# Convolution taps that read the products in PSUM, with a three-column correction between halves

**Profiler page.** How to read it: one execution, slowest core, us unless ns; L and a number is a source line. 1 busy time by engine, 2 the same in 40 slices (tenths; PEclk the granted TensorE clock), 3 DMA queues, 4 the chain that set the end, 5 groups by cost and what they waited for, 6 DMA issues and landing times. The chain is left out here.

```text
span 3251.6 us, 76240 instructions
## 1 busy us (share of the span) xinstructions
PE 2450.6 (75%) x32395; PEld 1668.1 (51%) x32395; DVE 1878.0 (58%) x3484; ACT 1546.9 (48%) x2675; POOL 1131.2 (35%) x1397
## 2 busy tenths in 40 slices
PE   3688875779668877577966887757795788875888
PEld 2466664326456666422645666642364566664235
DVE  4566554745557664474554766447456566635735
ACT  3465542662445554265245555326425545533642
POOL 2465553100246454310024555440003555544000
PEclk6798887899769887788977888878897689877889
DMA  1000000010000000001000000000100000000010
GB/s 54 2 2 2 3 2 1 1 44 7 8 2 2 2 2 3 1 1 51 1 8 2 2 2 2 2 1 1 51 1 8 2 3 2 2 2 1 1 51 7
DMA packets 35725, 27.85 MB, mean 9 GB/s; under 512 B 5022, under 2 KB 34726, under 8 KB 35366
## 3 DMA queue, kind: packets, MB, share of 16 engines
q1 hardware_dynamic: 35366, 22.75, 2.6%
HBM read 20.65 MB, written 2.10 MB: 7 GB/s over the span
## 5 line engine op out<-in xcount | busy, mean ns | idle before, releaser
L977 DVE SCALAR_TENSOR_TENSOR conv_acc<-conv_in,taps,conv_acc 128x512 f32<-128x512 f32 x576 | 550.4, 956 | 276.0 <-ACT conv_acc L790 262.1
L1569 DVE TENSOR_REDUCE row_max<-max_ps 128x2 f32<-128x1024 f32 x256 | 299.6, 1217 | 79.9 <-PE max_ps L1411 78.9
L1553 ACT ACTIVATE probs<-sT_ps 128x512 f32<-128x512 f32 x512 | 266.2, 612 | 63.1 <-PE sT_ps L1443 63.0
L509 PE MATMUL conv_ps<-hT,w_kqv 128*128 128x259 f32 x768 | 259.1, 468 | 8.7 <-ACT conv_in L784 8.7
L526 PE MATMUL work_ps<-ident,conv_in 128*128 128x128 f32 x768 | 143.4, 318 | 140.5 <-ACT conv_in L805 112.1
L1156 POOL TENSOR_TENSOR kq_ss<-kq_ss,minus_half 128x16 f32<-128x16 f32 x48 | 144.4, 3008 | 246.1 <-DVE kq_ss L988 245.8
L805 ACT ACTIVATE conv_in<-conv_acc 128x512 f32<-128x512 f32 x192 | 120.6, 628 | 205.1 <-DVE conv_acc L977 204.4
L1802 ACT ACTIVATE gate_silu<-gate_ps 128x512 f32<-128x512 f32 x144 | 85.6, 597 | 265.4 <-PE up_ps L1741 265.0
L1443 PE MATMUL sT_ps<-q_T,k_T 64*128 64x512 bf16 x512 | 167.7, 411 | 57.5 <-ACT probs L1553 43.6
L526 PEld LDWEIGHTS work_ps<-ident,conv_in 128*128 128x128 f32 x768 | 100.5, 161 | 183.7 <-ACT conv_in L805 142.2
L509 PEld LDWEIGHTS conv_ps<-hT,w_kqv 128*128 128x128 f32 x768 | 160.7, 230 | 56.1 <-issue 22.0
(11 more groups left out here) (334 smaller groups left out, 5645.3 us busy)
## 6 DMA issues: line engine op xcount, KB each, us to landing
gate_up_w<-in_L_ffn_e_gate SPq DMA_DIRECT2D x4, 1024.0 KB, 5.5
gate_up_w<-in_L_ffn_e_up SPq DMA_DIRECT2D x4, 1024.0 KB, 7.9
down_w<-in_L_ffn_e_down SPq DMA_DIRECT2D x8, 512.0 KB, 8.6
x<-in_L_attn_hidden_states SPq DMA_DIRECT2D x10, 256.0 KB, 3.9
out<-h_ffn SPq DMA_DIRECT2D x16, 128.0 KB, 2.5
w_kqv<-in_L_attn_Wv SPq DMA_DIRECT2D x1, 768.0 KB
wg<-in_L_attn_Wg SPq DMA_DIRECT2D x1, 768.0 KB
wo<-in_L_attn_Wo SPq DMA_DIRECT2D x1, 768.0 KB
```

Source lines behind the costliest of these rows:

```text
L509: m = pe.matmul(cv[:, s, 0:PAD + N], t.w[:, w * 128:(w + 1) * 128], t.hT[:, s, start:start + PAD + N], start=True, stop=True)
L977: ve.scalar_tensor_tensor(out=ac[:, b % 2, :, :], in0=pre[:, b % 2, :, j:j + N], scalar=t.taps[:, w, j:j + 1], in1=ac[:, b % 2, :, :], op0 ...
L1553: a.activation(pt[:, M % PR, e, :], sc[n % RING][:, :], ACT.Exp).then_inc(exp_ok, 1)
L1569: v.tensor_reduce(mx[:, s, q, h:h + 2], mb[u % 2][:, :, :], AX, ALU.max).then_inc(max_ok, 1)
```

**Starting point.**

| | before |
|---|---|
| device time, median of 3 (lowest to highest) | 3262.79 us (3250.05 to 3275.14) |
| the profiled execution: own time / span | 3253.94 / 3251.6 us |
| granted TensorE clock, mean | 0.835 |
| busy: PE / DVE / ACT / POOL | 2450.6 / 1878.0 / 1546.9 / 1131.2 us |

**Computes.**

```python
def _causal_depthwise_conv(x, w):          # w: [channels, 4]
    c, k = w.shape
    xt = jnp.transpose(x, (0, 2, 1))
    out = jax.lax.conv_general_dilated(xt, w[:, None, :], (1,), padding=[(k - 1, 0)],
              feature_group_count=c, dimension_numbers=('NCH', 'OIH', 'NCH'))
    return jnp.transpose(out, (0, 2, 1))

q = jax.nn.silu(_causal_depthwise_conv(hidden_states @ Wq, conv_q))
k = jax.nn.silu(_causal_depthwise_conv(hidden_states @ Wk, conv_k))
v = jax.nn.silu(_causal_depthwise_conv(hidden_states @ Wv, conv_v))
```

**Patch.** The products keep to PSUM: the two banks of `conv_ps` now hold one block each (both sequences, 512 columns, no run-in), ScalarE's first copy goes, its scaled copy reads PSUM, and VectorE's taps read the products in PSUM and add to the sum in SBUF, tap j over the columns from 3-j on. What the run-in gave to the first three columns of the second half comes from three saved columns (`edge`) of each of the 24 weight blocks, turned once per pass into `carry` and added by a small operation. SiLU writes to a tile of its own. The table `M` gets four values, one per unit, in place of each one, which are the old ones with a digit more, and `ring` keeps the jobs of a kind in their order. The scaled copy is now emitted at what was the mark of ScalarE's first copy. The core of the diff:

```diff
-    pre = p.sb("conv_in", [128, 2, 2, PAD + N])
-    sl = pre[:, :, :, :].rearrange(...)[:, :, 0:2 * N].rearrange(...)
+    sl = p.sb("conv_out", [128, 2, HALF, 2, CK])
+    edge, carry = (p.sb(n, [128, NCH, 2, PAD]) for n in ("conv_edge", "conv_carry"))
+    def conv(b):
+        return cv[:, b % 2, :].rearrange("p (s n) -> p s n", s=2)
 # the order of the two work_ps banks
+    latest = {}
+    for k, (mark, kind, u, n) in enumerate(ring):
+        latest[kind] = max(mark, latest.get(kind, mark - 1) + 0.001)
+        ring[k] = (latest[kind], kind, u, n)
 # TensorE
-                        if k:
-                            pe.wait_ge(conv_in, k)
+                        if k >= 2:
+                            pe.wait_ge(conv_done, 3 * (k - 1))
+                            pe.wait_ge(edges, min(k - 1, NCH))
+                            if k - 2 >= NCH:
+                                pe.wait_ge(heads, k - 1 - NCH)
                         w = weight_block(u, b)
-                        for s in range(2):
-                            m = pe.matmul(cv[:, s, 0:PAD + N], t.w[:, w * 128:(w + 1) * 128],
-                                          t.hT[:, s, start:start + PAD + N], start=True, stop=True)
-                        m.then_inc(conv_ps, 1)
+                        pe.matmul(conv(b), t.w[:, w * 128:(w + 1) * 128], t.hT[:, :, PAD + start:PAD + start + N],
+                                  start=True, stop=True).then_inc(conv_ps, 1)
 # ScalarE
-                        yield P * u + b + M["conv_in"] - (2.0 if k == 0 else 0.0)
+                        yield P * u + b + M["conv_init"][u] - (2.0 if k == 0 else 0.0)
                         a.wait_ge(conv_ps, k + 1)
-                        if k >= 2:
-                            read(k - 2)
-                        a.activation(pre[:, b % 2, :, :], cv[:, :, 0:PAD + N], ACT.Copy).then_inc(conv_in, 1)
-                        yield P * u + b + M["conv_init"] - (2.0 if k == 0 else 0.0)
-                        a.wait_ge(conv_in, k + 1)
                         if k >= 2:
                             a.wait_ge(silu, k - 1)
                         w = weight_block(u, b)
-                        a.activation(ac[:, b % 2, :, :], pre[:, b % 2, :, PAD:PAD + N], ACT.Copy,
+                        a.activation(ac[:, b % 2, :, :], conv(b), ACT.Copy,
                                      scale=t.taps[:, w, PAD:PAD + 1]).then_inc(conv_init, 1)
 # ScalarE, SiLU
                         a.wait_ge(conv_done, 3 * (12 * u + b + 1))
+                        if 12 * u + b >= 2:
+                            read(12 * u + b - 2)
 # VectorE
+                        if k == NCH:
+                            carried()
                         ve.wait_ge(conv_init, k + 1)
+                        if k >= NCH:
+                            ve.scalar_tensor_tensor(out=ac[:, b % 2, :, 0:PAD], in0=conv(b)[:, :, 0:PAD],
+                                                    scalar=t.taps[:, w, PAD:PAD + 1], in1=carry[:, w, :, :],
+                                                    op0=ALU.mult, op1=ALU.add).then_inc(heads, 1)
                         for j in range(PAD):
+                            d = PAD - j
                             if j:
                                 ve.wait_ge(conv_done, 3 * k + j)
-                            ve.scalar_tensor_tensor(out=ac[:, b % 2, :, :], in0=pre[:, b % 2, :, j:j + N],
-                                                    scalar=t.taps[:, w, j:j + 1], in1=ac[:, b % 2, :, :], op0=ALU.mult,
-                                                    op1=ALU.add).then_inc(conv_done, 1)
+                                if j == 1 and k >= NCH:
+                                    ve.wait_ge(heads, k + 1 - NCH)
+                            ve.scalar_tensor_tensor(out=ac[:, b % 2, :, d:N], in0=conv(b)[:, :, 0:N - d],
+                                                    scalar=t.taps[:, w, j:j + 1], in1=ac[:, b % 2, :, d:N],
+                                                    op0=ALU.mult, op1=ALU.add).then_inc(conv_done, 1)
+                            if j == 0 and k < NCH:
+                                ve.tensor_copy(edge[:, w, :, :], conv(b)[:, :, N - PAD:N]).then_inc(edges, 1)
+            def carried():
+                clink = linker(ve, cch)
+                ve.wait_ge(edges, NCH)
...
+                clink(ve.tensor_tensor(carry[:, :, :, :], edge[:, :, :, :], wj(0, PAD), ALU.mult))
...
+                clink(ve.tensor_tensor(col(carry, 0), col(carry, 0), col(edge, 2), ALU.add))
```

More of the change, by code:

```diff
@@ L315 @@
 M = dict(
[L316 to L325, removed]
@@ L326 @@
-    fixtures=-0.265, seg_in=3.289, decays=4.546, decay_step=-12.54, key_pow=3.357, key_ends=4.832, unit=7.601,
-    substitute=10.232, sub_step=0.189, expand=5.019, o_square=1.881, o_norm=1.983, tail=0.819)
+    z_mm=(-8.1469, -8.1469, -8.1469, -8.1469), stat_mm=(0.061, 0.061, 0.061, 0.061),
+    conv_mm=(-0.119, -0.119, -0.119, -0.119), tok_mm=(1.7178, 1.7178, 1.7178, 1.7178),
+    v_mm=(1.6953, 1.6953, 1.6953, 1.6953), seg_mm=(3.7968, 3.7968, 3.7968, 3.7968),
+    seg_step=(0.211, 0.211, 0.211, 0.211), key0_mm=(4.0478, 4.0478, 4.0478, 4.0478),
@@ new lines @@
+    key1_mm=(4.4441, 4.4441, 4.4441, 4.4441), key2_mm=(5.6874, 5.6874, 5.6874, 5.6874),
+    kk0_mm=(5.0151, 5.0151, 5.0151, 5.0151), kk1_mm=(5.1514, 5.1514, 5.1514, 5.1514),
+    sel_mm=(10.3134, 10.3134, 10.3134, 10.3134), x1_mm=(14.7828, 14.7828, 14.7828, 14.7828),
+    y10_mm=(15.1142, 15.1142, 15.1142, 15.1142), y11_mm=(14.9736, 14.9736, 14.9736, 14.9736),
+    x20_mm=(15.3112, 15.3112, 15.3112, 15.3112), x21_mm=(15.3656, 15.3656, 15.3656, 15.3656),
+    y20_mm=(15.9932, 15.9932, 15.9932, 15.9932), y21_mm=(16.0727, 16.0727, 16.0727, 16.0727),
@@ new lines @@
+    turn0_mm=(2.8814, 2.8814, 2.8814, 2.8814), turn1_mm=(2.9166, 2.9166, 2.9166, 2.9166),
+    out_mm=(3.3322, 3.3322, 3.3322, 3.3322), gate_mm=(-0.7209, -0.7209, -0.7209, -0.7209),
+    state_mm=(-0.1367, -0.1367, -0.1367, -0.1367), solve_mm=(0.3521, 0.3521, 0.3521, 0.3521),
+    update_mm=(0.7651, 0.7651, 0.7651, 0.7651), z_act=(-8.0908, -8.0908, -8.0908, -8.0908),
+    stat_act=(-7.3906, -7.3906, -7.3906, -7.3906), conv_init=(0.328, 0.328, 0.328, 0.328),
+    conv_silu=(1.032, 1.032, 1.032, 1.032), tok_out=(1.8925, 1.8925, 1.8925, 1.8925),
@@ new lines @@
+    v_out=(1.7244, 1.7244, 1.7244, 1.7244), squares=(-0.3688, -0.3688, -0.3688, -0.3688),
+    seg_exp=(4.0987, 4.0987, 4.0987, 4.0987), key0_out=(4.423, 4.423, 4.423, 4.423),
+    key1_out=(4.8643, 4.8643, 4.8643, 4.8643), key2_out=(5.8065, 5.8065, 5.8065, 5.8065),
+    sel_out=(10.3181, 10.3181, 10.3181, 10.3181), x1_out=(14.4095, 14.4095, 14.4095, 14.4095),
+    diagonal=(15.7327, 15.7327, 15.7327, 15.7327), x20_out=(15.7084, 15.7084, 15.7084, 15.7084),
+    x21_out=(10.3951, 10.3951, 10.3951, 10.3951), y20_out=(16.2809, 16.2809, 16.2809, 16.2809),
@@ new lines @@
+    y21_out=(16.4635, 16.4635, 16.4635, 16.4635), gate_silu=(-0.4838, -0.4838, -0.4838, -0.4838),
+    u_out=(0.5487, 0.5487, 0.5487, 0.5487), o_out=(1.1068, 1.1068, 1.1068, 1.1068),
+    turn0_out=(3.2267, 3.2267, 3.2267, 3.2267), turn1_out=(-3.4163, -3.4163, -3.4163, -3.4163),
+    z_vec=(0.0266, 0.0266, 0.0266, 0.0266), l_vec=(-3.5105, -3.5105, -3.5105, -3.5105),
+    stat_vec=(-0.9815, -0.9815, -0.9815, -0.9815), taps=(0.716, 0.716, 0.716, 0.716),
+    norms=(3.4652, 3.4652, 3.4652, 3.4652), normalise=(3.9649, 3.9649, 3.9649, 3.9649),
@@ new lines @@
+    kk0_out=(5.6922, 5.6922, 5.6922, 5.6922), kk1_out=(-2.1323, -2.1323, -2.1323, -2.1323),
+    flip=(13.2709, 13.2709, 13.2709, 13.2709), y1_out=(15.4458, 15.4458, 15.4458, 15.4458),
+    residual=(-0.2006, -0.2006, -0.2006, -0.2006), new_state=(1.5618, 1.5618, 1.5618, 1.5618),
+    variance=(2.4085, 2.4085, 2.4085, 2.4085), gated=(-1.1568, -1.1568, -1.1568, -1.1568),
+    projected=(3.7756, 3.7756, 3.7756, 3.7756), fixtures=(-0.2654, -0.2654, -0.2654, -0.2654),
+    seg_in=(3.2893, 3.2893, 3.2893, 3.2893), decays=(4.5455, 4.5455, 4.5455, 4.5455),
@@ L328 @@
+    decay_step=(-12.5397, -12.5397, -12.5397, -12.5397), key_pow=(3.3572, 3.3572, 3.3572, 3.3572),
+    key_ends=(4.8319, 4.8319, 4.8319, 4.8319), unit=(7.6011, 7.6011, 7.6011, 7.6011),
+    substitute=(10.2318, 10.2318, 10.2318, 10.2318), sub_step=(0.1892, 0.1892, 0.1892, 0.1892),
+    expand=(5.0185, 5.0185, 5.0185, 5.0185), o_square=(1.8805, 1.8805, 1.8805, 1.8805),
+    o_norm=(1.9833, 1.9833, 1.9833, 1.9833), tail=(0, 0, 0, 0.8189))
 HU = 6
@@ L378, in delta_net @@
         "z_ps", "z_ok", "e_ok", "l_in", "l_ok", "g_ok", "stat_ps", "stat_ok", "beta_ok", "fixed", "gate_chain"))
-    (conv_ps, conv_in, conv_init, conv_done, silu, tok_ps, tok_done, v_ps, v_done, sq_done, ss_done, ss_eps, rs_done, coef,
+    (conv_ps, conv_init, conv_done, edges, heads, cch, silu, tok_ps, tok_done, v_ps, v_done, sq_done, ss_done, ss_eps, rs_done, coef,
      kn_done, qn_done, qg_done, kend_done, seg_rhs, seg_ps, exp_done, decay, key_ps, key_done, kk_ps, kk_used,
```

(117 more changed lines are left out.)

29 lines of the change are left out of this document (14 added, 15 removed).

**Outcome.** Faster: a run takes 3.1% less time than it did.

| | before | after |
|---|---|---|
| device time, median | 3256.42 us (3248.39 to 3275.14, 4 runs) | 3158.07 us (3148.9 to 3167.97, 4 runs) |
| ratio, 95% interval | | 0.9687 (0.9641 to 0.9733) |
| profiled execution: own time / span | 3253.94 / 3251.6 us | 3167.97 / 3166.4 us |
| granted TensorE clock, mean | 0.835 | 0.854 |
| busy: DVE / ACT / POOL | 1878.0 / 1546.9 / 1131.2 us | 1799.3 / 1427.8 / 1055.0 us |

The kernel is 98 us faster, 3.1%. Apart from the copies that are gone and the correction that is new, every engine has its instructions in the same order as before, so the difference lies in durations and waits. The two profiled executions differ by 86 us and not by 98, as the one after is the slowest of its four runs.

What follows compares the result with a forecast made beforehand. The prediction saw the delta-rule stage bound by waits between engines in fixed orders, not by one engine. Savings summed to 195 us over 192 blocks; half, about 97 us, was counted, giving 3166 us, range 3085 to 3235.

Steps and rivals of the forecast that it cites:

- the copies: Delta-rule convolution: 192 copies of 597 ns removed from ScalarE, 115 us, about half of the summed savings expected to count.
- Taps at 750 ns for 955: Convolution taps on VectorE, reading PSUM: 0.2 us less each, 576 times, 115 us, as GpSimd's work in SBUF stretches them less.
- Half of each saving counts: Delta-rule stage: about half of 192 blocks are waited for, so about 97 of 195 us count, 3.0%.
- The correction at 33 us of VectorE plus six small operations a pass, half of it felt: Convolution on VectorE: 96 savings and 96 corrections at 0.17 us, 33 us, plus six multiplications per pass, 1 us each.
- TensorE about equal, and able to give gains back: Convolution products: one over 512 columns for two over 259, about equal; TensorE, busiest, may give back part of the gain.
- The way to a slower kernel: Convolution: taps from PSUM take 1.1 us, corrections delay VectorE, fixed order adds waits: 3310 us; slower by over 1%, chance 0.07.

**Why the prediction came out right, and which steps of it missed.**

The forecast was 3166 us (3085 to 3235) and the kernel took 3158. The direction and the lightened taps were foreseen, but that the sum landed within 8 us is in part luck, because two of its terms were off in opposite directions: it put 57 us on the copies and 41 on the taps less the correction, and the runs give 36 and 62.

**The main cause.** The gain comes mostly from the taps' source. With the copy back on ScalarE but the taps still reading PSUM the kernel took 3195 us; with the taps reading that copy in SBUF it took 3279. These 84 us are the larger part of what was undone; the copy itself is 36 us (3159 to 3195). Together 120 us; 22 of them are offset by what the change adds, since with both undone it was 3279 us beside 3257 for the kernel before. 36 + 84 - 22 = 98 us, the measured gain. In the profiled executions, counting the delta-rule stages alone, the source is 91 us, the copy 22 and the offset 17, 96 together, so the taps' source weighs more still. The granted clock of these stages was 0.83 with the taps in PSUM and 0.81 with them in SBUF. How much of the 84 us comes by way of that clock was not tried apart.

**Taps at 750 ns for 955.** Right: the mean is 744 ns. The forecast put the long taps down to GpSimd working beside them, from a minimum of 706 and a mean of 955 ns for one shape. The trace bears that out: three taps took 2.32 us beside no GpSimd product and 3.12 beside one, and after the change 2.30 whether or not there was one. The Trainium skill states it in the page SBUF — State Buffer, section Who interferes with whom: a VectorE instruction with two SBUF inputs contends with a GpSimd instruction that reads SBUF, and one with at most one SBUF input doesn't (outside the modes that use both ports). By that rule the tap, whose second input was the sum in SBUF, leaves the shared port once its first input is in PSUM; the runs agree, with 948 ns for SBUF and 744 for PSUM in otherwise equal kernels. One kind of GpSimd work does not fit it: beside the powers of 16 numbers, which read SBUF too and took 2.90 us, three taps with two SBUF inputs took 2.33 us.

**GpSimd's side was left out.** The forecast counted the stretch on VectorE alone. GpSimd's untouched instructions also became shorter: its decay products went from 1295 to 1049 ns and its busy time from 1131 to 1055 us; putting the taps back on SBUF brought 83 us back. This is the step that was missing from the sum. How much of the 84 us comes through GpSimd and how much through VectorE wasn't tried apart.

**Half of each saving counts.** That step failed as a common share. The forecast took the copies' 115 us on ScalarE and the taps' 115 on VectorE at one half, since engines were seen waiting in about half of the 192 blocks. The copies gave 36, about a third (22 in the delta-rule stages of the profiled executions); the taps' source gave 84, about two thirds of the 122 us by which the taps became shorter. The reason given for the copies, latency in one chain from product to SiLU, holds only in part: with a copy of the same size behind the scaled copy, where no tap waits for it, the kernel took 3183 us, still slower than 3159.

**The correction at 33 us of VectorE plus six small operations a pass, half of it felt.** The busy time is 36 us (96 of 222 ns and 96 of 154) plus 11 for the 24 others, which the forecast put at 1 us each and then left out of its sum. Felt are 7 to 8 us of these 47, less than half: that much shorter are the delta-rule stages of the profiled executions without it, whether the taps read PSUM (1913.7 to 1906.6 us) or SBUF (2026.9 to 2018.7). The whole time doesn't show it in the first case, 3169 us for 3159, as the feed-forward stages, which the edit doesn't touch, took 14 us longer at a lower clock; in the second it shows as about 0.4%.

**TensorE about equal, and able to give gains back.** The products went from 259.1 to 245.7 us and TensorE's idle time ahead of them from 8.7 to 2.3, and with correction and tap source undone the new layout of products and banks was 0.2% slower than the kernel before. The granted clock rose from 0.835 to 0.854 on average, but a give-back at the clock shows too: in the profiled execution after the change, the third pass's feed-forward stage ran at 0.85 in place of 0.89 and took 296.6 us in place of 286.5. Whether the denser stage before it brings that about stays open. In the first pass 4.9 of 24.6 us were given back, in the scan that follows the last convolution.

**The way to a slower kernel**, taps of 1.1 us from PSUM, didn't come: at this type and size PSUM is no slower a source, 697 to 751 ns against 706 at best from SBUF. The Trainium skill, page VectorE: DVE Perf Modes, section Rules for kernel authors, offers two ways for elementwise work on a matmul's output: accept the slowest mode from PSUM, or copy to SBUF first where many operations follow. Here, with three float32 taps per copy beside a busy GpSimd, the measurement decides against the copy: with it, read from SBUF, the kernel took 3279 us for 3159.

**What to carry to other kernels.**

Where one shape on VectorE has a median near its minimum and a mean far above it, look in the timeline at what GpSimd does beside the long ones. If both are slowed, moving one of VectorE's two inputs to PSUM can free both engines at once, and the engine whose code isn't touched belongs in the sum. Price each part of a change by its own engine: a common share of one half fitted neither here, as about a third of the copies' time counted and two thirds of the taps'. And where an experiment's difference is some 10 us, compare the stage that the edit touches: the untouched stages differed by up to 30 us between executions, with the granted clock.

**What the runs showed of the hardware.**

- VectorE, with both inputs in SBUF, and GpSimd can slow each other by a third or a quarter: three taps took 3.12 us beside GpSimd products and 2.32 beside none, and GpSimd's 128x512 decay products took 1.30 us on average while the taps read SBUF and 1.05 with one tap input in PSUM. GpSimd's powers of 16 numbers (2.90 us, beside three taps of 2.33) did not stretch the taps.
- In float32 VectorE adds a product in PSUM to a sum in SBUF as fast as one in SBUF: 747 against 750 ns in the median of two kernels that differ in that.
- ScalarE's scaled copy of 128x512 took 682 ns from PSUM and 722 from SBUF.
- The same 1284 matmuls of a feed-forward stage took 286.5 us at a granted clock of 0.89 and 293.5 to 296.6 at 0.85, in stages that no edit touched.
